# X kept as a unit triangle by a masked copy from the Gram matrix; no difference of identity and M on GpSimd

### Which function is being tuned?

```python
def step(S, inp):                      # the delta rule, over 2048 tokens
    q_t, k_t, v_t, b_t = inp
    pred = jnp.einsum('bhk,bhkv->bhv', k_t, S)
    delta = (v_t - pred) * b_t[..., None]
    S = S + k_t[..., :, None] * delta[..., None, :]
    o_t = jnp.einsum('bhk,bhkv->bhv', q_t, S)
    return (S, o_t)
...
h = jnp.square(jax.nn.relu(jnp.einsum('btd,edh->ebth', x, expert_fc)))
out_e = jnp.einsum('ebth,edh->ebtd', h, expert_proj)
output = jnp.einsum('ebtd,bte->btd', out_e, mask)
```

### What was edited?

X was the Gram matrix times a mask of -1 above the diagonal, written to the shared fp32 tile. Now a tile of its own, `unit`, is filled with identities once, and `copy_predicated` on VectorE copies the Gram matrix into it where the mask is not zero. So X has the other sign and a unit diagonal. The signs of `pair` and of the level mask are turned to match. `F` then gives M + XM instead of -XM, and `Fr_` is the identity minus that; the 32 `ImM_` on GpSimd are gone, and `unit_diagonal` is one more GpSimd instruction in the ramp, behind `root_consts()`. X no longer passes through `f32_t`, so `P32` waits for the low part of k instead of that of X, and `X32` for the low part of X of the chunk before.

```diff
-        ImM = sb("ImM", [P, NS, P])
+        unit = sb("unit", [P, NS, P])
@@ VectorE
-                    fr.on(Gp[b], kl_ok[b], kh_ok[b])
-                    dve.tensor_tensor(h4(f32_t, b), bank4(KG_BANK[b]), up_neg[:].unsqueeze(1).to_broadcast([P, H, P]),
-                                      ALU.mult).then_inc(X32_ok[b], 1)
+                        dve.wait_ge(unit_ok, 1)
+                    fr.on(Gp[b])
+                    fr.on(Xl_ok[b], Xh_ok[b], back=1)
+                    dve.copy_predicated(h4(unit, b), up_strict[:].bitcast(I32).unsqueeze(1).to_broadcast([P, H, P]),
+                                        bank4(KG_BANK[b])).then_inc(X32_ok[b], 1)
...
-                    dve.tensor_copy(h4(XT[0][a % 2], b), h4(f32_t, b)).then_inc(Xh_ok[b], 1)
+                    dve.tensor_copy(h4(XT[0][a % 2], b), h4(unit, b)).then_inc(Xh_ok[b], 1)
...
-                    fr.on(PTp[b], Xl_ok[b], Xh_ok[b])
+                    fr.on(PTp[b], kl_ok[b], kh_ok[b])
...
-                    lv.on(Fp[b], ImM_ok[b])
-                    dve.tensor_tensor(h4(Fr[m % 2], b), bank4(level_bank(m, b)), h4(ImM, b), ALU.add).then_inc(F_ok[b], 1)
+                    lv.on(Fp[b])
+                    dve.tensor_tensor(h4(Fr[m % 2], b), ident[:].unsqueeze(1).to_broadcast([P, H, P]),
+                                      bank4(level_bank(m, b)), ALU.subtract).then_inc(F_ok[b], 1)
@@ GpSimd
-                    c(pool.memset(up_neg[:], -1.0))
-                    select(up_neg[:], 0, -1, [[1, P]], ALU.is_gt)
+                    c(pool.memset(up_strict[:], 1.0))
+                    select(up_strict[:], 0, -1, [[1, P]], ALU.is_gt)
...
-                        select(pair[:], 0, 1, [[-2, P // 2]], ALU.not_equal, 1.0)
-                        c(pool.memset(lvl_mask[:], 1.0))
+                        select(pair[:], 0, 1, [[-2, P // 2]], ALU.not_equal, -1.0)
+                        c(pool.memset(lvl_mask[:], -1.0))
...
+                def unit_diagonal():
+                    pool.tensor_copy(unit[:], ident[:].unsqueeze(1).to_broadcast([P, NS, P])).then_inc(unit_ok, 1)
...
-                    pool.tensor_tensor(h4(XT[1][a % 2], b), h4(f32_t, b), h4(XT[0][a % 2], b),
+                    pool.tensor_tensor(h4(XT[1][a % 2], b), h4(unit, b), h4(XT[0][a % 2], b),
                                        ALU.subtract).then_inc(Xl_ok[b], 1)
...
-                def ImM_(m, b):
-                    lv = At(pool, m)
-                    stage_of(pool, m, NL - 1, b, dM_ok, last_dM_ok)
-                    lv.on(F_ok[b], back=1)
-                    pool.tensor_tensor(h4(ImM, b), ident16[:].unsqueeze(1).to_broadcast([P, H, P]), h4(Ms[last(m)], b),
-                                       ALU.subtract).then_inc(ImM_ok[b], 1)
...
                     root_consts()
+                    unit_diagonal()
                     rstd_of(2)
...
-                    ImM_(i, 0)
-                    ImM_(i, 1)
```

More of the change, by code:

```diff
@@ L119, in build_program @@
         pair = sb("pair", [P, P // 2])
-        up_neg = sb("up_neg", [P, P])
+        up_strict = sb("up_strict", [P, P])
         up_incl = sb("up_incl", [P, P])
@@ L220, in build_program @@
         krn_ok, orn_ok, root_ok = sem("krn_ok"), sem("orn_ok"), sem("root_ok")
+        unit_ok = sem("unit_ok")
         qh_ok, ql_ok, sig_ok, gate_ok = (gb(n) for n in ("qh_ok", "ql_ok", "sig_ok", "gate_ok"))
@@ L224, in build_program @@
         pair_ok = gb("pair_ok")
-        Z0_ok, M0p, M0_ok, ImM_ok = (gb(n) for n in ("Z0_ok", "M0p", "M0_ok", "ImM_ok"))
+        Z0_ok, M0p, M0_ok = (gb(n) for n in ("Z0_ok", "M0p", "M0_ok"))
         Lp, Lp_ok, dMp, dM_ok, dZp, dZ_ok = (gb(n) for n in ("Lp", "Lp_ok", "dMp", "dM_ok", "dZp", "dZ_ok"))
@@ L2273, in _ @@
             def _(pool):
-                for s in (*kl_ok, *Xl_ok, *Pl_ok, *ImM_ok, og_ok, root_ok, yg_ok):
+                for s in (*kl_ok, *Xl_ok, *Pl_ok, og_ok, root_ok, yg_ok):
                     pool.sem_inc(s, 1)
@@ L2466, in ramp @@
                     X_l(1, 1)
-                    ImM_(0, 0)
                     gate_y(1)
-                    ImM_(0, 1)
                     P_l(1, 1)
@@ L2532, in tail @@
                     X_l(14, 1)
-                    ImM_(13, 0)
-                    ImM_(13, 1)
                     P_l(14, 0)
@@ L2547, in tail @@
                     gate_y(35)
-                    ImM_(14, 0)
-                    ImM_(14, 1)
                     send_y(35)
@@ L2559, in tail @@
                     ogm(14)
-                    ImM_(15, 0)
-                    ImM_(15, 1)
                     P_l(15, 1)
```

### What does the profiler show before the change?

The page is one execution under the profiler, slowest core; times in us unless marked ns, Lnnn a source line. Parts: engine busy times, 40 slices in busy tenths (PEclk is TensorE's granted clock), DMA queues, the critical chain, the costliest instruction groups (busy, mean ns, idle before and its releaser), DMA issues.

```text
span 792.3 us, 22185 instructions
## 1 busy us (share of the span) xinstructions
PE 765.0 (97%) x8994; PEld 647.4 (82%) x8994; DVE 528.3 (67%) x1153; ACT 348.8 (44%) x760; POOL 390.1 (49%) x407
## 2 busy tenths in 40 slices
PE   6979999999999999999999999999999999999986
PEld 5957988888888888888888887888788887879853
DVE  6695465575655657456575667777777767677788
ACT  4813534454444543445344453443444444435432
POOL 3815363553635436354363545546463645445351
PEclk9999999999999999999999999999999999999999
DMA  9508932533336333263333632404142323322076
GB/s 301 191 28 335 330 142 114 195 141 146 128 115 221 135 125 127 115 236 125 121 127 119 235 116 79 163 17 182 51 135 107 128 108 128 129 108 94 30 225 221
DMA packets 37748, 116.25 MB, mean 147 GB/s; under 512 B 3664, under 2 KB 24400, under 8 KB 27664
## 3 DMA queue, kind: packets, MB, share of 16 engines
q1 hardware_dynamic: 33904, 104.62, 36.1%
q0 software_dynamic: 3744, 10.23, 3.9%
HBM read 101.33 MB, written 13.50 MB: 145 GB/s over the span
## 4 chain that ended last, share of the span: by engine, by line
PE 80%; DVE 8%; issue 5%; POOL 5%; DMA 1%; another core or an unknown queue 0%; ACT 0%; DVEq 0%; POOLq 0%; SPq 0%
PE bank L504 18%; PE bank L515 15%; PE bank L548 7%; PE bank L533 6%; PE bank L580 5%; PE bank L480 4%; PE bank L478 3%; PE bank L479 3%; PE bank L620 2%; PE bank L638 2%; PE bank L629 2%; PE bank L722 2%; POOL XTl L2396 2%; PE bank L560 2%; POOL ImM L2416 2%
## 5 line engine op out<-in xcount | busy, mean ns | idle before, releaser
L515 PE MATMUL bank<-wts,hT 128*128 128x256 f32 x624 | 170.9, 393 | 0.0
L504 PE MATMUL bank<-xsT,wts 128*128 128x128 f32 x1248 | 166.0, 281 | 0.4 <-ACT xsT L1152 0.3
L504 PEld LDWEIGHTS bank<-xsT,wts 128*128 128x128 f32 x1248 | 150.5, 192 | 11.2 <-issue 11.1
L1757 DVE TENSOR_TENSOR Pm<-bank,lvl_mask 128x256 f16<-128x256 f32 x180 | 68.3, 419 | 68.5 <-PE bank L620 65.1
L515 PEld LDWEIGHTS bank<-wts,hT 128*128 128x128 f32 x624 | 105.4, 191 | 7.3
L2396 POOL TENSOR_TENSOR XTl<-f_t,XTh 128x512 f16<-128x512 f32 x32 | 39.9, 1254 | 138.4 <-DVE XTh L1697 138.3
L1768 DVE TENSOR_TENSOR M<-bank,M 128x256 f16<-128x256 f32 x180 | 68.9, 419 | 52.9 <-PE bank L629 52.1
L1198 ACT CAST Z<-bank 128x256 f16<-128x256 f32 x180 | 59.4, 376 | 99.8 <-PE bank L638 99.7
L1143 ACT ACTIVATE hT<-bank 128x512 f32<-128x512 f32 x78 | 46.7, 599 | 46.8 <-PE bank L504 46.7
L548 PE MATMUL bank<-xT,wq_sb 128*128 128x128 f32 x512 | 63.2, 277 | 0.4 <-DVE qT16l L1702 0.4
L580 PE MATMUL bank<-wvg_sb,xT 128*128 128x512 f32 x128 | 62.7, 612 | 0.0
(11 more groups left out here) (247 smaller groups left out, 1951.2 us busy)
## 6 DMA issues: line engine op xcount, KB each, us to landing
wts<-in_fc SPq DMA_DIRECT2D x39, 1024.0 KB
wts<-in_pj SPq DMA_DIRECT2D x39, 1024.0 KB
wts<-in_x SPq DMA_DIRECT2D x10, 512.0 KB, 7.1
wts<-y_d SPq DMA_DIRECT2D x4, 1024.0 KB, 9.1
out_x<-wts SPq DMA_DIRECT2D x16, 256.0 KB, 2.2
xn_d<-wts SPq DMA_DIRECT2D x3, 1024.0 KB, 5.0
x_first<-in_x SPq DMA_DIRECT2D x4, 512.0 KB, 17.5
wts<-in_x SPq DMA_DIRECT2D x4, 256.0 KB, 3.6
```

What stands on the lines that cost most here:

```text
L504: ins = pe.matmul(psum[bank[n]][:, (c % 4) * P:(c % 4 + 1) * P], fcw[r][:, k, c * P:(c + 1) * P], xsT[:, k, :], start=(k == 0), stop=(k == ...
L515: ins = pe.matmul(psum[bank[0]][:, 0:D], hT[:, c, :], pjw[r][:, c, :], start=(c == 0), stop=(c == HC - 1))
L1757: dve.tensor_tensor(h4(Pms[last(m)], b).rearrange("p h (n c) -> p h n c", c=s), half4(level_bank(m, b)).rearrange("p h (n c) -> p h n c", ...
```

### How fast was the old version?

| | |
|---|---|
| median of 3 runs | 793.43 us (793.31 to 795.04) |
| span of the profiled execution | 792.3 us |
| PE busy | 765.0 us (97%), 8994 instructions |
| PEld busy | 647.4 us (82%) |
| DVE busy | 528.3 us (67%), 1153 instructions |
| ACT busy | 348.8 us (44%) |
| POOL busy | 390.1 us (49%), 407 instructions |
| chain that ended last | PE 80%, DVE 8%, issue 5%, POOL 5%, DMA 1% |

### What did the forecast say?

TensorE was taken to set the pace almost everywhere, so only its idle waits could come back. From 793.4 us, 1.7 for the F waits and 0.1 for less crowding came off: 791.6 us, range 788.5 to 796.0.

### What happened to the run time?

The edit hardly moved the run time (-0.24%).

The changed kernel takes 792.34 us (median of 8 runs, 791.16 to 793.50) against 793.79 us before (8 runs, 793.31 to 795.33). The ratio over all these runs is 0.9976, with a 95% interval of 0.9967 to 0.9985, or 1.9 us less (0.15% to 0.33%); the two medians alone differ by 1.45 us. The profiled execution took 793.50 us with a span of 791.7 us.

A forecast was written before the change was run, and what follows sets the result against it.

The forecast's parts named there:

- the wait as it stands at VectorE: VectorE's F addition waits for GpSimd's ImM, 1.7 us in 5 waits; claimed to go entirely.
- 2.3 us in 7 cases: TensorE's weight load for the product with Z: its waits for VectorE's F addition, in two-tile steps and the end.
- crowding of VectorE by GpSimd: VectorE slightly less crowded without the differences: perhaps a few tenths of a us more; 0.1 us counted in the sum.
- TensorE hides the change in the three-tile steps: TensorE sets the pace almost everywhere; three-tile steps would absorb even masked copies at half rate.
- 37 us less work on GpSimd: 32 ImM differences of about 1.16 us each go; time returns only where TensorE stands still for them.
- P, freed from the wait for the low part of X: The P product need no longer wait for X low; no such wait shows, so 0 counted.
- the fill fits into GpSimd's idle time: Unit diagonal, one GpSimd pass of some 2 us, fits the 4.01 us GpSimd stands before the third rstd.
- a masked copy at half rate: Strongest rival: copy 1.4 us instead of 0.68, two-tile steps longer, about 799 us; slower by over 0.2% given 0.18.

### Why was the prediction right, and where its terms were off?

The prediction was 791.6 us, 1.8 us below the 793.4 us measured before it. Measured were 792.34 us against 793.79 us, a ratio of 0.9976 or 1.9 us less. The size is right, but two terms of the sum were off, each by about 0.5 us and in opposite directions. That they cancelled is luck.

**The main cause is that the F operation no longer waits for the difference of identity and M on GpSimd, in the steps with two expert tiles.** The end of such a step in the kernel before, VectorE and TensorE's weight load:

```profile
572.97 0.69 DVE L1774 TENSOR_TENSOR XTl<-bank,ImM 128x512 f16<-128x512 f32 x1
574.00 0.69 DVE L1774 TENSOR_TENSOR XTl<-bank,ImM 128x512 f16<-128x512 f32 x1 [0.34 <-POOL ImM L2416]
...
574.09 0.43 PEld L659 LDWEIGHTS bank<-Z,XTl 128*128 128x128 f16 x4
574.75 0.22 PEld L659 LDWEIGHTS bank<-Z,XTl 128*128 128x128 f16 x4 [0.23 <-DVE XTl L1774]
```

and in the changed kernel:

```profile
574.80 1.29 DVE L1762 TENSOR_TENSOR XTl<-ident,bank 128x512 f16<-128x512 f32 x2 [0.34 <-PE bank L637]
...
575.92 0.65 PEld L645 LDWEIGHTS bank<-Z,XTl 128*128 128x128 f16 x8
```

The second F operation waited 0.34 us for GpSimd; now the two run back to back, and the eight weight loads without a break. The step shrank by 0.23 us, from 42.52 to 42.29, which is TensorE's wait and not VectorE's: 1.15 us over five steps (213.10 to 211.95 us). That it is the wait and nothing else in the change is shown by two kernels. With differences of the old length put back on GpSimd and awaited, the step was 42.54 us (the whole kernel took 798.99 us, for another reason told below); with slightly shorter ones (1.04 us instead of 1.15) put back and not awaited it was 42.29 us, and the whole kernel took 793.26 us. The same shorter ones, awaited, gave 42.32 us: they were done in time.

**The step that was off: the wait as it stands at VectorE was counted in full.** The prediction took 1.7 us, the five waits of 0.34 us at the F operation. TensorE was still loading the weights that only need the first F operation, from 574.09 to 574.52 us, behind matmuls of the expert layer. So it stood still for the last 0.23 of the 0.34 us, and 5 x 0.23 = 1.15 us came back. The weight load's own idle time, 0.23 us in the row above, was the right figure. The prediction had named these waits too, 2.3 us in 7 cases: five are these, and the other two, 0.53 and 0.58 us, lie in the last chunk and are waits for VectorE with no wait for GpSimd before it.

**The other term that was off: crowding of VectorE by GpSimd.** The prediction allowed 0.1 us. In the last chunk (between the R subtractions of chunks 14 and 15) two differences ran beside VectorE's products that weigh y, which read both inputs from SBUF, and these lie on the way to the last R subtraction. VectorE and GpSimd, kernel before:

```profile
764.90 1.76 DVE L1835 TENSOR_TENSOR wts<-wts,xT 128x512 f32<-128x512 f32 x2 [0.62 <-DMA wts<-y_d]
766.92 2.24 DVE L1835 TENSOR_TENSOR wts<-wts,xT 128x512 f32<-128x512 f32 x2
769.08 0.68 DVE L1780 TENSOR_TENSOR ru<-v_sb,bank 128x512 f32<-128x512 f32 x1
...
771.81 0.68 DVE L1790 TENSOR_TENSOR R_l<-ru,R_h 128x512 f16<-128x512 f32 x1
...
764.36 1.16 POOL L2416 TENSOR_TENSOR ImM<-ident,wk_sb 128x512 f32<-128x512 f16 x1 [3.42 <-DVE wk_sb L1768]
767.08 1.53 POOL L2416 TENSOR_TENSOR ImM<-ident,wk_sb 128x512 f32<-128x512 f16 x1 [1.56 <-DVE wk_sb L1768]
```

VectorE, changed kernel:

```profile
764.88 1.29 DVE L1824 TENSOR_TENSOR wts<-wts,xT 128x512 f32<-128x512 f32 x2 [0.34 <-DMA wts<-y_d]
766.43 1.28 DVE L1824 TENSOR_TENSOR wts<-wts,xT 128x512 f32<-128x512 f32 x2
767.70 0.69 DVE L1769 TENSOR_TENSOR ru<-v_sb,bank 128x512 f32<-128x512 f32 x1
```

The four products took 1.76 and 2.24 us in pairs beside the differences, and 1.29 and 1.28 us without them. The first products begin within 0.02 us of each other in the two traces, and the last R subtraction comes 1.38 us earlier. With the shorter differences put back and not awaited the pairs took 1.71 and 2.12 us again, so this is their running, not the wait for them. The Trainium skill, page "SBUF — State Buffer", section "Who interferes with whom", says that a VectorE instruction with two SBUF inputs contends with a GpSimd instruction that reads SBUF, and that the order of issue decides which of the two is blocked. The trace agrees: the first product, at 764.90 us, met a difference that ran until 765.52, and its pair took 0.47 us longer; the second difference, started behind a product at 767.08, took 1.53 us instead of 1.16.

About half of that is lost again before the end: from the last R subtraction to the end of the span it takes 24.0 us instead of 23.2. So crowding was worth some 0.6 us in all, where the prediction had 0.1. The two traces show what takes over. Before, the product with the inverse waited for the low part of R on VectorE, which started at 771.81 us; now ScalarE's copies stand last. TensorE before, then ScalarE and TensorE in the changed kernel:

```profile
772.63 0.19 PE L478 MATMUL bank<-R_h,wk_sb 128*128 128x64 f16 x1 [0.89 <-DVE R_l L1790]
...
770.37 0.59 ACT L1209 COPY wts<-bank 128x512 f32<-128x512 f32 x1 [3.10 <-PE bank L721]
770.85 1.08 ACT L1189 CAST XTh<-bank 128x512 f16<-128x512 f32 x2
...
772.03 0.19 PE L464 MATMUL bank<-R_h,wk_sb 128*128 128x64 f16 x1 [1.25 <-ACT XTh L1189]
```

The copy of the first output sum stands ahead of the casts of the refinement in ScalarE's list, and waits for a sum on TensorE.

**The sum closes.** The kernel before (second profile) and the changed kernel with its fill of the unit tile moved behind the low part of the first k (792.32 us) are a pair with the same start, both with the first R subtraction at 103.73 us and a clock of 1.000 and 0.999. Between them: two-tile steps 213.10 - 211.95 = 1.15 us, last chunk 21.70 - 20.34 = 1.36 us, end 23.26 - 23.98 = -0.72 us, together 1.79 us; their spans are 791.8 and 790.0 us. The wait is 1.15 us of it and the crowding in the last chunk 0.64.

**What was right.** That TensorE hides the change in the three-tile steps: their median is 49.12 us before and 49.14 in the changed kernel. That 37 us less work on GpSimd would bring less than 2 us. That P, freed from the wait for the low part of X, brings nothing to the two-tile steps: with everything but the awaited differences as in the changed kernel, they are as long as before it (42.54 and 42.52 us). That the fill fits into GpSimd's idle time: it took 1.04 us, half of what was said, and GpSimd idled 3.96 us behind it.

**The rival did not come.** The strongest one was a masked copy at half rate, 1.4 us each and 799 us in all. It took 0.728 us in the mean against 0.686 for the product it replaced, and putting the product back changed no step by more than 0.01 us. The kernel that did come out at 799 us was another: with differences of the old length put back into the changed kernel and awaited, GpSimd's P differences came half a microsecond later in relation to VectorE, so that VectorE's copy of M ran 1.79 us instead of 1.26 beside them, in every three-tile step, and TensorE waited 0.76 us for what follows it instead of 0.23. The kernel before has the same differences without this. It differs in that its pairs run without a gap; those put back write to one tile, so the second of a pair waits 0.17 us for the first. That gap is not all of the shift: GpSimd's product for y then took 0.87 us instead of 0.71 and the issue of its transfer 1.31 us instead of 1.06. What set those off was not followed.

**What stays open.** With the shorter differences put back and awaited, the steps of its trace add up to some 0.6 us less than before the change, and the timing says 1.5 us (ratio 0.9981, interval 0.9972 to 0.9990). About 0.6 us of the gap can be the late landing of y in that one profile: its last chunk took 22.09 us, and 21.48 in the kernel that did not await the same differences. The rest may lie in the start, which scatters by 2 us together with the granted clock; it was not followed.

### What carries over to other kernels?

Count a removed wait where the engine that bounds the kernel stood idle (0.23 us), not where the freed engine did (0.34 us): what lies between is slack that the bounding engine had anyway. Ask of work that leaves an engine off the path not only who waited for it, but beside what it ran: here the crowding was worth 1.4 us at the last R subtraction, more than the 1.15 us of all the waits, and half of it was lost again to the next one in line. When profiles of the same kernel start 2 us apart, compare step lengths and pairs with the same start, not spans.

### What did the runs show of the hardware that was not expected?

- `copy_predicated` with 128x512 fp32 from PSUM and a broadcast mask from SBUF takes 0.728 us in the mean, 0.04 more than a product of the same operands.
- A GpSimd subtraction of 128x512, fp16 inputs and fp32 result, took 1.04 us when both inputs were one broadcast fp16 tile, and 1.15 when one of them was a full tile.
- The first 105 us vary from run to run by 2 us. TensorE, after being busy for 8.6 to 9.5 of the 10 us from 40 to 50 us, waits there for VectorE's routing. Both profiles of the kernel before and the one with the late fill show the full 2.4 GHz granted in every 10 us up to 110 us; the changed kernel shows 0.83 of it in the mean from 60 to 70 us, and the four others 0.66 from 50 to 60 us, mixtures of that level and 1.2 GHz. Over 33 runs of the kernel before, the 11 with a mean clock of 1.000 took 793.4 us in the mean, and those with 0.995, 0.996 and 0.997 took 794.3, 794.8 and 794.3.
- VectorE once stood 2.56 us at 686 us with no releaser in the profile, and the step was 1.0 us longer by it; seven other profiles do not have it.
